# Layer 2, turns of x and the dense product moved around the two halves of the interactions

## The edit

In `interact`, behind the first half of the products, groups 0 and 1 of the next tile are turned, where only group 0 was. For tiles 1 and 2 layer 2 of the tile before follows there, both its halves; for the last tile it is the dense part of layer 1 of that tile and layer 3 of the tile before. Behind the second half stand, for all but the last tile, the dense part, layer 3 of the tile before and the turn of group 2, then `turn_pairs`. Group 3 is turned between `turn_pairs` and the pairs part of layer 1 for tiles 0 and 1; for tile 2 it is turned after its layer 2, which there stays behind its layer 1. VectorE and ScalarE run their activations and copies in the matching order.

```diff
--- before.py
+++ after.py
@@ -343,9 +343,13 @@
                     if half == 1:
                         mm.then_inc(g_summed, 1)
                     else:
-                        if t > 0:
+                        turn_next(t, 0, 1)
+                        if 0 < t < NT - 1:
+                            layer2(t - 1, 0)
+                            layer2(t - 1, 1)
+                        elif t == NT - 1:
+                            layer1_dense(t)
                             layer3(t - 1)
-                        turn_next(t, 0)
 
             def turn_pairs(t):
                 pe.wait_ge(z_cleared, 1)
@@ -410,14 +414,22 @@
                     pe.wait_ge(weights_loaded, WEIGHTS)
 
                     pe.wait_ge(small_placed, len(twos) + 1)
-                layer1_dense(t)
-                turn_next(t, 1)
+                if t < NT - 1:
+                    layer1_dense(t)
+                    if t > 0:
+                        layer3(t - 1)
+                turn_next(t, 2)
                 turn_pairs(t)
-                turn_next(t, 2)
+                if t < NT - 2:
+                    turn_next(t, 3)
                 layer1_pairs(t)
-                turn_next(t, 3)
-                layer2(t, 0)
-                layer2(t, 1)
+                if t == NT - 2:
+                    layer2(t, 0)
+                    layer2(t, 1)
+
+                    turn_next(t, 3)
+            layer2(NT - 1, 0)
+            layer2(NT - 1, 1)
             layer3(NT - 1)
 
         def place(eng_copy, t, g):
@@ -517,12 +529,16 @@
             dve.wait_ge(weights_loaded, WEIGHTS)
             for t in range(NT):
                 if t > 0:
-                    keep_y(t - 1)
+                    activate1(t - 1)
                 place_next(t, 0)
+                if t > 0:
+                    activate2(t - 1)
                 take_pairs(t)
                 place_next(t, 2)
-                activate1(t)
-                activate2(t)
+                if t > 0:
+                    keep_y(t - 1)
+            activate1(NT - 1)
+            activate2(NT - 1)
             keep_y(NT - 1)
 
         @block.scalar
@@ -612,12 +628,18 @@
             place_small(len(twos) - 1)
             act.wait_ge(weights_loaded, WEIGHTS)
             for t in range(NT):
+                if 0 < t < NT - 1:
+                    activate1(t - 1)
+                place_next(t, 1)
+                if t > 0:
+                    activate2(t - 1)
                 pack_pairs(t)
                 keep_turned(t)
-                place_next(t, 1)
-                activate1(t)
+                if t == NT - 2:
+                    activate1(t)
                 place_next(t, 3)
-                activate2(t)
+            activate1(NT - 1)
+            activate2(NT - 1)
 
 # ---- launch: one core; inputs and outputs as the reference has them ----
 def kernel(**inputs):
```

## The program it belongs to

```python
e = jnp.stack([tbl_0[ids[:, 0]], ..., tbl_25[ids[:, 25]]], axis=1)          # 512 x 26 x 128
combined = jnp.concatenate([dense[:, None, :], e], axis=1)                 # 512 x 27 x 128
interactions = jnp.einsum('bfd,bgd->bfg', combined, combined)
iu, ju = jnp.triu_indices(27, k=1)
z = jnp.concatenate([dense, interactions[:, iu, ju]], axis=1)              # 512 x (128 + 351)
h = jnp.concatenate([z, dense], axis=1)                                    # 512 x 607
h = jnp.maximum(h @ W_top1 + b_top1, 0.0)                                  # 512 x 512
h = jnp.maximum(h @ W_top2 + b_top2, 0.0)                                  # 512 x 256
y = h @ W_top3                                                             # 512 x 1
```

## Where the time went without the edit

| what | value |
|---|---|
| median of 3 runs | 115.87 us (114.47 to 116.68) |
| the profiled execution's own time | 113.73 us |
| its span in the profile | 111.8 us |
| granted TensorE clock | 1.0 of full speed |
| busy: PE | 93.9 us (84%) |
| busy: DVE, ACT, POOL | 60.0 us, 59.0 us, 70.3 us |
| chain that ended last: PE / DVE / issue / ACT / DMA | 65% / 12% / 10% / 7% / 3% |
| first product of the interactions of tiles 0, 1, 2, 3 starts at | 54.86, 68.73, 81.88, 96.79 us |
| layer 2 of tile 2 runs from its first product to the start of tile 3's interactions | 94.91 to 96.79 us |

### One profiled run, no edit

One profiled execution on the slowest core, in us unless ns is written; L12 is line 12 of the kernel. 1 busy time (PEld: TensorE's weight loads), 2 busy tenths in 40 slices (PEclk: granted clock), 3 DMA queues, 4 the chain that ended last, 5 costly groups with the idle time before them and its releaser, 6 DMA issues.

```text
span 111.8 us, 3486 instructions
## 1 busy us (share of the span) xinstructions
PE 93.9 (84%) x1491; PEld 76.1 (68%) x1491; DVE 60.0 (54%) x145; ACT 59.0 (53%) x111; POOL 70.3 (63%) x72
## 2 busy tenths in 40 slices
PE   0569997999999999999777699888987589947792
PEld 0225884775878888888556698678975469936790
DVE  5559929979799999995025321352213252115111
ACT  5099899499999999996302313023410051402121
POOL 3777868777788787777777677767776750000000
DMA  2996899999936796446221112211221120000000
GB/s 56 292 251 157 206 262 307 228 243 230 208 92 205 228 272 148 120 121 171 64 75 53 53 47 67 56 53 47 66 57 51 48 66 10 0 6 6 0 6 1
DMA packets 6643, 12.94 MB, mean 116 GB/s; under 512 B 2840, under 2 KB 3362, under 8 KB 6628
## 3 DMA queue, kind: packets, MB, share of 16 engines
q1 hardware_dynamic: 4579, 8.52, 28.9%
q0 software_dynamic: 2048, 4.20, 14.8%
HBM read 12.70 MB, written 0.01 MB: 114 GB/s over the span
## 4 chain that ended last, share of the span: by engine, by line
PE 65%; DVE 12%; issue 10%; ACT 7%; DMA 3%; SPq 1%; DVEq 0%; ACTq 0%
PE g_bank L341 11%; PE h_both L371 11%; PE g_bank L304 10%; PE g_bank L309 9%; PE h_both L304 5%; PE h_both L309 5%; DVE hot L461 5%; PE x_bank L325 4%; ACT table_hi L537 3%; PE m_bank L382 3%; DMA table<-in_tbl 3%; PE t_bank L382 3%; DVE z_wide L479 3%; DVE table_lo L465 2%; ACT zt L591 2%
## 5 line engine op out<-in xcount | busy, mean ns | idle before, releaser
L266 POOL DMA_INDIRECT rows<-in_tbl,ids_sb x64 | 69.5, 1085 | 20.3 <-issue 18.9
L461 DVE TENSOR_SCALAR hot<-ids_wide,row_of 125x512 fp32r<-125x512 f16 x64 | 27.3, 482 | 4.1 <-ACT ids_wide L564 4.0
L341 PE MATMUL g_bank<-xt 128*27 128x26 f32 x1024 | 13.3, 192 | 6.5 <-issue 5.4
L341 PEld LDWEIGHTS g_bank<-xt 128*27 128x27 f32 x1024 | 11.2, 104 | 9.1 <-issue 8.2
L304 PE MATMUL g_bank<-hot,table_hi 125*128 125x512 f32 x44 | 14.5, 460 | 1.2 <-DVE hot L461 1.0
L465 DVE TENSOR_TENSOR table_lo<-table,table_hi 125x512 fp32r<-125x512 f32 (+1 forms) x20 | 14.5, 723 | 1.4 <-ACT table_hi L537 1.3
L545 ACT ACTIVATE distance<-ids_wide,row_of 125x512 f32<-125x512 f16 x22 | 14.7, 724 | 0.1
L434 ACT COPY z<-z_wide 128x78 f32<-128x78 f32 (+3 forms) x16 | 2.8, 242 | 22.6 <-DVE z_wide L479 22.6
L537 ACT CAST table_hi<-table 125x1024 fp32r<-125x1024 f32 (+1 forms) x10 | 11.3, 1126 | 3.1 <-DMA table<-in_tbl 3.1
L304 PEld LDWEIGHTS g_bank<-hot,table_hi 125*128 125x128 f32 x44 | 8.8, 208 | 5.9 <-DVE hot L461 1.8
L371 PE MATMUL h_both<-zt,w_pairs 128*128 128x128 f32 x96 | 11.8, 279 | 1.0 <-ACT zt L591 0.6
(11 more groups left out here) (52 smaller groups left out, 78.4 us busy)
## 6 DMA issues: line engine op xcount, KB each, us to landing
table<-in_tbl SPq DMA_DIRECT2D x7, 448.0 KB
table<-in_tbl SPq DMA_DIRECT2D x3, 560.0 KB
rows<-in_tbl,ids_sb POOLq DMA_INDIRECT x64, 4.7
ids_wide<-ids_by_table SPq DMA_DIRECT2D x1, 640.0 KB, 9.6
w<-in_W_top SPq DMA_DIRECT2D x1, 512.0 KB
table<-in_tbl SPq DMA_DIRECT2D x7, 52.0 KB
ids_wide<-ids_by_table SPq DMA_DIRECT2D x1, 256.0 KB, 4.7
dense_sb<-in_r_dense_features SPq DMA_DIRECT2D x1, 256.0 KB, 5.8
```

Of the source, the lines that this page charges most:

```text
L266: pool.indirect_dma_start(rows[:, t % RB, place_of[s], :], None, tables[s - 1], bass.IndirectOffsetOnAxis(ids_sb[:, t, s - 1:s], 0),).then ...
L341: mm = pe.matmul(gram[S * j:S * j + F, :, half, i], xt[:, s, 0:F], xt[:, s, 0:M], start=True, stop=True)
L461: nc.vector.tensor_scalar(hot[:, q, c, :], ids_wide[0:TR, i, :], row_of[:, c:c + 1], None, ALU.is_equal).then_inc(hot_ready_v, 1)
```

## Measured

The kernel now needs 1.2% more time.

The changed kernel took 116.19 us (median of 12 runs, 114.35 to 117.66); the kernel before took 115.09 us in the 12 runs beside it (113.34 to 116.68). The ratio is 1.012, 95% interval 1.006 to 1.018: slower by about 1.4 us, within 2%. The comparisons leave out runs that lie well above the fastest of their kernel, so a ratio is not the quotient of the two medians.

What follows compares the result with a forecast made beforehand. From 54.86 us on TensorE was taken to bound the kernel. Later last interactions (+0.5), the exposed dense product (+1.2) and the shrunken issue gap (-1.3) gave about +0.4 us on 115.87: predicted 116.2 us, range 114.1 to 117.9.

Steps and rivals of the forecast that it cites:

- within 2%: Whole kernel: the changed time lies within 2% of the time before, chance 0.67; slower by over 2% had 0.13.
- Slower instructions between the halves give the supply time: Interactions: turns and layer 2 between the halves let instruction supply catch up, against idle gaps of 1.16 and 1.29 us.
- one gap of about 1.3 us in tile 2's second half: Tile 2, second half of the interactions: one issue gap of about 1.3 us stays, so it ends near 88.0 us.
- Tile 2's interactions 3.3 us sooner: Start of tile 2's interactions: 78.6 us for 81.88, mostly by layer 2 put off and two issue gaps shrinking.
- Some 2.5 us idle: Between tile 2's halves: TensorE arrives at about 80.4 us, group 1's gathered rows of the last tile land at 83.0.
- gathers that do not move: Gathers: they start 1.25 us apart, the last at 90.5 us, and land 2.5 us later, as before.
- The wait for the copy of group 3: Last tile: group 3 is turned after layer 2, so interactions wait about 1.0 us for its copy on ScalarE.
- costs its length, while about 1.3 of the last tile's issue gap of 1.56 us disappears: Last tile: the dense product, 1.16 us, leaves its place under VectorE's transposition; about 1.3 us of issue gap goes.
- a delay of 0.5 us: Start of the last tile's interactions: near 97.3 us for 96.79, entered in the sum as +0.5.
- the strongest way to be faster: Tiles 2 and 3: slower instructions close the issue gaps wholly and gathers run a microsecond sooner, giving 113.5 us.

## Review

### Why the prediction was right, and the term that it lacked

The prediction was 116.2 us, 0.3 us more than the 115.87 us then known, with "within 2%" as the likeliest: a gain in the issue gaps, the idle times in which TensorE waits for nothing that the profile shows, would be taken back by new waits. The measured median was 116.19 us and the ratio 1.012. That it would be slower, and within 2%, was right. That the two medians agree to 0.01 us is luck: the kernel before took 115.09 us in the twelve runs beside it, and on that the same sum gives about 115.5 us.

The main cause of the slowdown was no term of the sum: the clock of TensorE falls from 2.4 to 1.2 GHz in the last tile, and its last pairs product takes 4.47 us instead of 2.94. With six idle-filling products added to the changed kernel, in the wait that the dense product had filled, the clock held in 9 of 10 runs and the ratio was 1.003 (0.999 to 1.008); with the last tile's dense product alone put behind its second half the clock held in 9 of 11 and the ratio was 0.997 (0.991 to 1.002); and the kernel before, with that one product moved ahead, had the low clock in 6 of 6 runs and a ratio of 1.018 (1.007 to 1.030).

- "Slower instructions between the halves give the supply time": right. The eight halves of the interactions took 14.6 us in all after and 19.1 us before, and tile 2's two gaps of 1.16 and 1.29 us were gone. The prediction kept one gap of about 1.3 us in tile 2's second half; there was none. The supply itself was argued from the gaps alone, but the traces bear it out. Counted in product records from tile 0's first, the gaps of the kernel before stand at records 143, 269, 523, 775, 903 and 1155, and those of the changed kernel, in another order of work, at 142, 269 and 1155. In all seven traces every gap stands within a record of one of these places, but for the 0.81 us that are the wait for a copy. So where a gap stands goes by the number of instructions ahead of it and not by which work they are: the places lie 126 to 128 records, or a multiple of that, apart. Whether TensorE idles at such a place depends on the order of the work. What refills the supply there no run shows.
- Tile 2's interactions 3.3 us sooner: measured from tile 0's start, 24.40 us for 27.02, 2.6 us sooner. Tile 0's gap did not shrink but moved, 1.28 us in the dense product for 1.31 us in the turn of group 1, at record 269 both times.
- "Some 2.5 us idle" for the gathered rows of group 1 of the last tile, with gathers that do not move: the mechanism was right and the size varies, 0.4 us in the changed kernel's profile, 1.1 us with the dense product put back, 2.5 us with the filling products. The gathers have no fixed distance to TensorE's work. In these three profiles the last gather started 34.4, 35.6 and 36.8 us after tile 0's first interaction product, and the wait grew with it; in the kernel before it was 35.6 us.
- The wait for the copy of group 3, about 1.0 us predicted: 0.81 us. With the dense product behind and this turn ahead of layer 2 again it was gone, and the kernel took 0.987 of the time before, where it took 0.997 with the late turn; with four runs of the first the intervals of the two overlap.
- The dense product "costs its length, while about 1.3 of the last tile's issue gap of 1.56 us disappears": right, if the clock holds. The last tile took 13.10 us with the filling products and 13.07 us before; the gap shrank to 0.48 us, and 0.38 with the filling products.
- The step that failed is what that sentence leaves out, a term put at nothing: the dense product had kept TensorE busy during VectorE's transposition. Without it TensorE idles 1.82 us there for 0.73, and the mean clock was low in every one of the twelve runs. The last tile took 14.73 us, 1.66 more than before, where the sum gave 0.1 less.
- That error of 1.8 us was met by one of 2.0 us the other way, and this too is luck. In the profile tile 3 had a lead of 1.5 us, measured from tile 0's start, where the sum gave it a delay of 0.5 us. From tile 2's first product to its second half the sum had 6.7 us and the profile 4.95, mostly because the wait for gathered rows was 0.4 and not 2.5 us; the second half took 1.80 us for 2.7, without its gap; and tile 2 began 0.7 us later than the sum had it. Behind that the sum was right: 9.3 us from there to tile 3's interactions, 9.27 measured.
- The outcome named as the strongest way to be faster, 113.5 us by vanished gaps and sooner gathers, did happen in part: the gaps of tile 2 vanished and the last gather started 0.7 us sooner in the profile, and that profile without its clock loss of 1.6 us would stand at about 112.8 us (an estimate, 114.38 less 1.6). That holds for this execution, with its early gathers. With the clock held by the filling products the median was 114.41 us, level with the kernel before.

### What to carry to other kernels

Work that fills a wait may be worth more than its length: before it is moved to a place where TensorE is busy anyway, add up TensorE's busy time around the wait that stays, and look at the granted clock there and at what runs right behind it. When the idle time is unavoidable, a few products without use in it tell at once whether the clock is the cost. And when work moves ahead to close gaps, check each transfer and copy that it now meets earlier, since it may not come sooner.

### What the runs showed of the hardware

The fall of the clock needed no long single wait. In the changed kernel no wait of TensorE in the last tile was over 1.82 us, and with the dense product behind, one execution had the clock fall after a gap of 1.84 us between small products, with 0.46 us busy in the two microseconds before. The Trainium skill, page "TensorE: Matmul & The Clock Gate", section "A second HAM failure mode: psum-queue depth-cycling", tells of a clock that swings because TensorE idles briefly and often between groups of products. The changed kernel's trace agrees in this much, that a fall followed on gaps and waits of 0.5 to 1.8 us in the last tile; it shows one fall and one return, not a swing.

The length of the gap does not decide by itself. A gap of 1.71 us in tile 0 was followed by a fall in one kernel, one of 1.70 us at the same place in another was not, nor was the gap of 1.56 us in the last tile of the kernel before. And the same kernel differs from run to run: 9 of 27 runs of the kernel before, 2 of 11 with the dense product put back and 12 of 12 of the changed kernel had a mean clock below 0.99.

In the kernel before the eight halves of interactions, of the same 64 products each, took between 1.27 and 3.2 us at a granted clock of 1.0. Most of what is above 1.8 us is issue gaps, which stand at the same few counts of instructions in all seven traces, whatever the order of the work. Why the first half of the last tile takes 1.27 us, where others without a gap take 1.8 us, is open.
